# Two graph layers on eight cores: tile 0 of the first aggregation in fp32, x in one load, and six warm-up matmuls between two pieces of the projection

### What does this kernel compute?

```python
def reference(x, adj, L0_gnn_kernel, L1_gnn_W):
    x = _layernorm(x + _L0_gnn_ref(x, adj, L0_gnn_kernel), axis=-1)
    x = _layernorm(x + _L1_gnn_ref(x, adj, L1_gnn_W), axis=-1)
    return x

# _L0_gnn_ref
t = jnp.einsum('bnm,bmf->bnf', a, x)
out = jax.nn.relu(jnp.einsum('bnf,fd->bnd', t, kernel))
mask = (jnp.sum((x != 0).astype(jnp.float32), axis=-1, keepdims=True) > 0).astype(jnp.float32)
return out * mask

# _L1_gnn_ref
deg = jnp.sum(adj, axis=-1, keepdims=True)
agg = jnp.einsum('bij,bjf->bif', adj, x) / jnp.maximum(deg, EPS)
cat = jnp.concatenate([x, agg], axis=2)
return jax.nn.relu(jnp.einsum('bnf,of->bno', cat, W))
```

### Which lines change?

Row tile 0 of the first aggregation is done as eight fp32 matmuls on the unscaled `adj_in` and `y` (`aggregate_plain`), needing neither a scale nor the two fp16 parts. Its ReLU and mask go through ScalarE (`relu_first`), and its x is taken from `xt` by TensorE transposes (`transpose_x`), as is that of tile 1. The fp16 parts of adjacency tile 0, which the second layer still needs, are made last. `y_h` and `x_up` move from GpSimd to ScalarE. x comes in one load behind adjacency tile 4, not in three. The scales are made one column at a time. The projection of tile 0 for the second layer is split in two, and the warm-up matmuls are 20 instead of 16, with six more behind the first piece of the projection of y.

```diff
-    WARM_UPS = 16
+    WARM_UPS, FILLERS = 20, 6
...
-            def load_x(part):
-                first, end = X_PARTS[part]
-                sp.dma_start(x_in[:, first:end], x[:, first:end]).then_inc(x_loaded[part], 16)
-
             sp.dma_start(k_in[:], k0).then_inc(k_loaded, 16)
             for p in range(PIECES):
                 load_xt(p)
-            load_adj(0)
-            load_adj(1)
-            load_x(0)
-            load_adj(2)
+            for i in range(4):
+                load_adj(i)
             sp.dma_start(w_in[:], w1).then_inc(w_loaded, 16)
-            load_adj(3)
-            load_x(1)
             load_adj(4)
-            load_adj(5)
-            load_x(2)
-            load_adj(6)
-            load_adj(7)
+            sp.dma_start(x_in[:], x).then_inc(x_loaded, 16)
+            for i in range(5, T):
+                load_adj(i)
...
-
-            def y_high(p):
-                pool.wait_ge(ys_ready, 1)
-                pool.wait_ge(yf_ready[p], 1)
-                nc.gpsimd.tensor_scalar(y_h[:, pair(p), 0:F], y[:, pair(p)], y_s[:], 1.0, ALU.mult, ALU.mult).then_inc(yh_ready, 1)
+            nc.gpsimd.memset(y[:, :, F:F + 2], 1.0).then_inc(consts, 1)
+            nc.gpsimd.memset(col(eps0, 0), LN_EPS / X1_UP ** 2).then_inc(eps0_ready, 1)
 
...
-            def x_scaled(i):
-
-                nc.gpsimd.tensor_scalar(col(up, i), col(scale, OF_ADJ[i]), y_s[:], 1.0, ALU.mult, ALU.mult).then_inc(up_ready, 1)
-                pool.wait_ge(x_loaded[X_PART_OF[i]], 16)
-                pool.wait_ge(up_ready, i + 1)
-                nc.gpsimd.tensor_scalar(x_up[:, i], x_in[:, i], col(up, i), 1.0, ALU.mult, ALU.mult).then_inc(xup_ready, 1)
+                nc.gpsimd.tensor_scalar(adj_h[:, i], adj_in[:, i], col(scale, i), 1.0, ALU.mult, ALU.mult).then_inc(adjh_ready, 1)
+
+            def units(i):
+
+                nc.gpsimd.tensor_scalar(col(up, i), col(scale, i), y_s[:], 1.0, ALU.mult, ALU.mult).then_inc(up_ready, 1)
+                pool.wait_ge(up_ready, i)
                 nc.gpsimd.tensor_scalar(col(eps0, i), col(up, i), col(up, i), LN_EPS / X1_UP ** 2, ALU.mult, ALU.mult).then_inc(eps0_ready, 1)
 
             def norm0(i):
@@ -201,18 +184,23 @@
                 pool.wait_ge(less_ready, i + 1)
                 nc.gpsimd.tensor_scalar(x1[:, i], pre0[:, i], col(less_mean, i), rstd[:, 0, i:i + 1], ALU.add, ALU.mult).then_inc(x1_ready, 1)
 
-            y_high(0)
-            y_high(1)
+            pool.wait_ge(ys_ready, 1)
+            adj_high(1)
+            units(1)
+            adj_high(2)
+            units(2)
+            adj_high(3)
+            norm0(0)
+            units(3)
+            norm0(1)
+            adj_high(4)
+            units(4)
+            norm0(2)
+            for i in range(5, T):
+                adj_high(i)
+                units(i)
+                norm0(i - 2)
             adj_high(0)
-            y_high(2)
-            y_high(3)
-            x_scaled(0)
-            adj_high(1)
-            x_scaled(1)
-            for i in range(2, T):
-                adj_high(i)
-                x_scaled(i)
-                norm0(i - 2)
             norm0(T - 2)
             norm0(T - 1)
...
+            def aggregate_plain(first, end):
+
                 if first == 0:
-                    pe.wait_ge(adjh_ready, i + 1)
-                    if i == 2:
-                        pe.wait_ge(masked_ready, 1)
-                    if i >= 3:
-                        pe.wait_ge(pre0_ready, i - 2)
-                        pe.wait_ge(deg_kept_ready, i - 2)
+                    pe.wait_ge(adj_loaded[0], 16)
                 for k in range(first, end):
-                    if i == 0 and k % PER == 0:
+                    if k % PER == 0:
+                        pe.wait_ge(yf_ready[k // PER], 1)
+                    last = nc.tensor.matmul(agg_ps[0][:, 0:F + 1], adj_block(adj_in, 0, k), y[:, k, 0:F + 1], start=(k == 0), stop=(k == T - 1))
+                if end == T:
+                    last.then_inc(agg0_done, 1)
...
+            def transpose_x(i):
+
+                pe.wait_ge(yl_ready, 3 + i)
+                for k in range(FT):
+                    last = nc.tensor.transpose(tr_ps[i][:, k * P:(k + 1) * P], xt_in[:, i // PER, k, i % PER * P:(i % PER + 1) * P], ident[:])
+                last.then_inc(xtr_done, 1)
+
...
                     nc.tensor.matmul(uz_ps[i % 2][:], x1t_l[:, i, k], w_h[:, k], start=False, stop=False)
+
+            def project_uz_low(i):
                 if i == 0:
                     pe.wait_ge(wl_ready, 1)
                 for k in range(FT):
...
+            def project_uz(i):
+                project_uz_high(i)
+                project_uz_low(i)
+
+            def warm_up(n):
+                for _ in range(n):
+                    nc.tensor.matmul(agg_ps[2][:, 0:2 * P], warm[:, 0:P], warm[:], start=True, stop=True)
+
             pe.wait_ge(warm_ready, 1)
-            for _ in range(WARM_UPS):
-                nc.tensor.matmul(agg_ps[2][:, 0:2 * P], warm[:, 0:P], warm[:], start=True, stop=True)
+            warm_up(WARM_UPS)
             pe.wait_ge(k_loaded, 16)
             project_y(0)
             pe.wait_ge(ident_ready, 1)
             pe.wait_ge(k_mag_ready, 1)
             nc.tensor.transpose(k_ps[0:1, 0:P], k_mag[:], ident[:]).then_inc(k_top_done, 1)
+            warm_up(FILLERS)
             project_y(1)
 
-            pe.wait_ge(consts, 7)
...
+
+            aggregate_plain(0, 4)
+            sum_magnitudes(1, mag_ready[1])
+            aggregate_plain(4, T)
+            sum_magnitudes(2, mag_ready[2], before=1)
             high_y_high(1)
             high_y_low(1)
             low_y_high(1)
-            sum_magnitudes(WA3)
+            sum_magnitudes(3, mag_ready[3], before=2)
+            transpose_x(0)
+            transpose_x(1)
             high_y_high(2)
             high_y_low(2)
+            low_y_high(2)
+            sum_magnitudes(OF_W, w_mag_ready, before=3)
+            high_y_high(3)
             transpose_x1(0)
-            low_y_high(2)
-            for i in range(3, T):
-                if i + 1 < T:
-                    sum_magnitudes(i + 1)
+            high_y_low(3)
+            sum_magnitudes(4, mag_ready[4], before=OF_W)
+            low_y_high(3)
+            transpose_x1(1)
+            project_uz_high(0)
+            high_y_high(4)
+            sum_magnitudes(5, mag_ready[5], before=4)
+            project_uz_low(0)
+            project_uz(1)
+            high_y_low(4)
+            transpose_x1(2)
+            low_y_high(4)
+            for i in range(5, T):
+
+                c = (i + 1) % T
+                sum_magnitudes(c, mag_ready[c], before=i)
                 high_y_high(i)
                 project_uz(i - 3)
                 high_y_low(i)
...
+            def y_high(p):
+                if p == 0:
+                    act.wait_ge(ys_ready, 1)
+                act.wait_ge(yf_ready[p], 1)
+                nc.scalar.activation(y_h[:, pair(p), 0:F], y[:, pair(p), 0:F], ACT.Copy, scale=y_s[:]).then_inc(yh_ready, 1)
+
+            def relu_first():
+                act.wait_ge(kept0_ready, 1)
+                act.wait_ge(agg0_done, 1)
+                nc.scalar.activation(rel0[:], agg_ps[0][:, 0:F], ACT.Relu, scale=kept0[:]).then_inc(rel0_ready, 1)
+
+            def x_scaled(i):
+
+                act.wait_ge(up_ready, i)
+                if i == 1:
+                    act.wait_ge(xtr_done, 2)
+                else:
+                    act.wait_ge(x_loaded, 16)
+                source = tr_ps[1][:, 0:F] if i == 1 else x_in[:, i]
+                nc.scalar.activation(x_up[:, i], source, ACT.Copy, scale=col(up, i)).then_inc(xup_ready, 1)
...
             abs_x(3)
-            abs_adj(0)
+            for p in range(PIECES - 1):
+                y_high(p)
             abs_adj(1)
+            y_high(PIECES - 1)
             abs_adj(2)
+            relu_first()
+            abs_adj(3)
             abs_w()
-            abs_adj(3)
+            x_scaled(1)
+            abs_adj(4)
             root(0, 0)
+            root(0, 1)
+            x_scaled(2)
+            x1t_high(0)
             w_high()
-            abs_adj(4)
-            x1t_high(0)
-            root(0, 1)
-            for i in range(3, T):
+            abs_adj(5)
+            x1t_high(1)
+            x_scaled(3)
+            root(0, 2)
+            take_z(0)
+            take_u(0)
+            for i in range(4, T):
+                if i < T - 1:
+                    abs_adj((i + 2) % T)
                 root(0, i - 1)
-                if i + 2 < T:
-                    abs_adj(i + 2)
                 take_z(i - 3)
                 x1t_high(i - 2)
+                x_scaled(i)
                 take_u(i - 3)
...
+            def add_x_first():
+                dve.wait_ge(xtr_done, 1)
+                dve.wait_ge(rel0_ready, 1)
+                nc.vector.tensor_tensor(pre0[:, 0], rel0[:], tr_ps[0][:, 0:F], ALU.add).then_inc(pre0_first, 1)
+
...
```

(164 more changed lines are left out.)

13 lines of the change are left out of this document (2 added, 11 removed).

### Where does the old version spend its time?

How to read it: one execution, slowest core, us unless ns; L and a number is a source line. 1 busy time by engine, 2 the same in 40 slices (tenths; PEclk the granted TensorE clock), 3 DMA queues, 4 the chain that set the end, 5 groups by cost and what they waited for, 6 DMA issues and landing times.

```text
span 81.1 us, 1546 instructions; the slowest of 8 cores (80.1 to 81.1 us)
## 1 busy us (share of the span) xinstructions
PE 71.4 (88%) x560; PEld 55.6 (69%) x560; DVE 52.6 (65%) x153; ACT 29.1 (36%) x70; POOL 33.5 (41%) x57
## 2 busy tenths in 40 slices
PE   4999999148999999979999999999999999999600
PEld 3677787105778877548686868866868888889500
DVE  0031245997487997789979682815322999697870
ACT  6136756690010922648471514232512111111110
POOL 5000006799999999999987902020000000000000
PEclk9999999965569999999999999999999999999985
DMA  1897999998898000000000000000000000080202
GB/s 20 282 188 222 344 372 370 284 109 217 333 408 325 24 0 0 0 12 4 0 0 0 4 0 8 0 0 0 0 0 0 0 8 0 0 259 34 95 34 96
DMA packets 3031, 8.22 MB, mean 101 GB/s; under 512 B 336, under 2 KB 592, under 8 KB 3024
## 3 DMA queue, kind: packets, MB, share of 16 engines
q1 hardware_dynamic: 3024, 8.13, 32.5%
HBM read 7.08 MB, written 1.05 MB: 100 GB/s over the span
## 4 chain that ended last, share of the span: by engine, by line
PE 59%; POOL 19%; issue 12%; DVE 5%; ACT 1%; POOLq 0%; DVEq 0%
POOL adj_h L189 6%; PE agg_ps L293 5%; PE agg_ps L294 5%; PE agg_ps L295 5%; POOL y_h L185 5%; PE agg_ps L339 4%; PE agg_ps L276 4%; PE agg_ps L271 4%; PE uz_ps L329 4%; PE uz_ps L334 4%; PE uz_ps L330 4%; PE uz_ps L225 4%; PE agg_ps L265 3%; POOL up L193 3%; POOL x_up L196 3%
## 5 line engine op out<-in xcount | busy, mean ns | idle before, releaser
L434 ACT ACTIVATE std<-moments,eps 128x1 f32<-128x1 f32 x16 | 4.7, 295 | 29.4 <-DVE moments L533 29.4
L265 PE MATMUL agg_ps<-y_h,adj_h 128*128 128x257 f16 x64 | 9.9, 295 | 3.2 <-POOL adj_h L189 1.8
L511 DVE SCALAR_TENSOR_TENSOR adj_l<-adj_in,scale,adj_h 128x1024 f16<-128x1024 f32 x8 | 10.6, 1326 | 3.0 <-POOL adj_h L189 3.0
L294 PE MATMUL agg_ps<-z_l,adj_h 128*128 128x256 f16 x40 | 10.9, 273 | 0.0
L293 PE MATMUL agg_ps<-z_h,adj_h 128*128 128x256 f16 x40 | 10.9, 273 | 0.0
L295 PE MATMUL agg_ps<-z_h,adj_l 128*128 128x256 f16 x40 | 10.9, 273 | 0.0
L196 POOL TENSOR_SCALAR x_up<-x_in,up 128x256 f32<-128x256 f32 x8 | 9.8, 1228 | 1.3 <-POOL up L193 1.3
L189 POOL TENSOR_SCALAR adj_h<-adj_in,scale 128x1024 f16<-128x1024 f32 x8 | 9.0, 1119 | 1.3 <-DVE scale L497 1.3
L276 PE MATMUL agg_ps<-y_h,adj_l 128*128 128x257 f16 x64 | 9.3, 292 | 0.0
L415 ACT ACTIVATE adj_l<-adj_in 128x1024 bf16<-128x1024 f32 x8 | 8.4, 1049 | 2.4 <-DMA adj_in<-adjt 2.3
L265 PEld LDWEIGHTS agg_ps<-y_h,adj_h 128*128 128x128 f16 x64 | 5.8, 103 | 5.0 <-POOL y_h L185 2.2
(11 more groups left out here) (105 smaller groups left out, 142.7 us busy)
## 6 DMA issues: line engine op xcount, KB each, us to landing
adj_in<-adjt SPq DMA_DIRECT2D x8, 512.0 KB, 12.8
xt_in<-xt SPq DMA_DIRECT2D x4, 256.0 KB, 5.2
x_in<-x SPq DMA_DIRECT2D x2, 256.0 KB, 11.0
w_in<-w SPq DMA_DIRECT2D x1, 512.0 KB, 10.5
x_in<-x SPq DMA_DIRECT2D x1, 512.0 KB, 16.5
out<-res SPq DMA_DIRECT2D x1, 512.0 KB, 3.2
k_in<-k SPq DMA_DIRECT2D x1, 256.0 KB, 3.4
out<-res SPq DMA_DIRECT2D x1, 256.0 KB, 2.5
```

Of the source, the lines that this page charges most:

```text
L265: nc.tensor.matmul(agg_ps[i % 3][:, 0:F + 1], adj_block(adj_h, i, k), y_h[:, k, 0:F + 1], start=(k == 0), stop=False)
L294: nc.tensor.matmul(bank[:, 0:F], adj_block(adj_h, i, k), z_l[:, k], start=False, stop=False)
L511: nc.vector.scalar_tensor_tensor(adj_l[:, i], adj_in[:, i], col(scale, OF_ADJ[i]), adj_h[:, i], ALU.mult, ALU.subtract).then_inc(adjl_read ...
```

### How fast was the old version?

| what | us |
|---|---|
| median of 3 runs | 84.29 |
| lowest and highest run | 83.52, 85.05 |
| the profiled execution's own time | 82.89 |
| span of the profile, core 2 | 81.1 |
| TensorE matmul busy in that span | 71.4 (88%) |
| VectorE busy | 52.6 (65%) |
| GpSimd busy | 33.5 (41%) |
| ScalarE busy | 29.1 (36%) |

### What happened to the run time?

The edit saved 5.7% of the run time.

The changed kernel takes 79.01 us (78.81 to 81.32, 4 runs) against 83.91 us (83.40 to 85.05, 4 runs) of the kernel before: ratio 0.943, 95% interval 0.934 to 0.952. It is 4.9 us faster. The profiled execution took 78.91 us, with a span of 76.3 us (81.1 before).

A forecast was written before the change was run, and what follows sets the result against it. Until about 24 us GpSimd and its handovers, not TensorE, were taken as the bound: 4.0 us ahead at tile 1, less 0.6 for transposes and 0.3 for handovers, gave about 3.1 us, 84.29 to 81.2 us, range 79.0 to 83.0.

The forecast's parts named there:

- TensorE being freed of GpSimd's hand-overs in the first tiles: From the projection of y to about 24 us, TensorE waits less for GpSimd; tile 1 ends near 22 us, 4.0 us ahead.
- The fp32 tile: Tile 0 of the first aggregation in fp32 takes about 3.8 us, from 15.2 to 19.0 us, without waiting for a scale.
- adj_h of tile 1: GpSimd, freed of y_h and x_up, makes it during tile 0, near 19.2 us; tile 1 then ends near 22 us.
- The forecast's fear: Before tile 1, VectorE makes scale 1 only behind three y_low, so TensorE may stand idle; part of the 83.8 us case.
- The warm-ups: Ten more matmuls ahead of the first aggregation cost about 1.1 us, less where a higher clock halves them.
- New hand-overs on ScalarE and VectorE: Small handovers on engines that get y_h, x_up and the first ReLU take back perhaps 0.3 us.
- the two later stretches: Behind about 24 us TensorE is busy 4.00 of 4 and 16.00 of 16 us, so earlier gains should reach the end.
- the two transposes of x: TensorE's transposes of x for the first tiles take back about 0.6 us of the gain.
- The strongest rival of the forecast: TensorE idles before tiles 1 and 2, keeps the low clock, and ten warm-ups eat the gain: 83.8 us; no separate chance.

### Why was the prediction right, and where it was too small?

Forecast were 81.2 us, a gain of 3.1 us, from TensorE being freed of GpSimd's hand-overs in the first tiles. Measured were 79.01 us, a gain of 4.9 us: the mechanism was right and the sum too small. The time lies only 0.01 us inside the forecast range, which began at 79.0 us; that it lies inside at all is luck.

**The main cause.** Before, TensorE could not start the first aggregation without a chain of small steps on other engines (y's scale, the tile's scale, GpSimd's `adj_h` and `y_h`), and spent 11.6 us from the end of the projection to the end of tile 1. With tile 0 as eight fp32 matmuls on unscaled data it needs 7.0 us, as it has 3.7 us of work that waits for no scale, under which the first `adj_h` is made. The changed kernel with `y_h`, and `x_up` of tiles 2 to 7, put back on GpSimd still had a span 3.95 us shorter than the kernel before, of the 5.1 us of the whole change. Moving `y_h` and `x_up` to ScalarE alone, in the kernel before, gave 2.15 us. The two overlap by about 1.0 us (3.95 + 2.15 - 5.1), and beside the fp32 tile the relief is worth 1.15 us. The 3.95 us are not the fp32 tile's alone: that kernel also has the new order of work, x in one load and `y_l` read from PSUM.

**The fp32 tile: right.** It was put at 3.8 us, from 15.2 to 19.0 us, and took 3.7 us, from 14.89 us to the start of tile 1 at 18.64 us, without a wait.

**adj_h of tile 1: right, somewhat early.** It was expected at 19.2 us and came at 18.4 us, so that tile 1 ended at 21.47 us, not 22, and was 4.5 us ahead instead of 4.0. GpSimd made it as soon as the scale was there. The forecast's fear that the scale would come late behind three `y_l` did not come true: these took 0.75 us each and the scale was made at 16.94 us, right behind TensorE's sum of magnitudes. In the kernel before GpSimd had `y_h` to make as well. The Trainium skill says in "SBUF — State Buffer", section "Who interferes with whom", that a VectorE instruction with two inputs in SBUF contends with a GpSimd instruction that reads SBUF. The trace agrees: before, the two last `y_h` on GpSimd took 2.76 us together beside VectorE's `adj_l` and `y_l`, and the first two 1.36 us; on ScalarE three in a row take 0.65 us each. GpSimd's lines of the kernel before:

```profile
12.63 1.36 POOL L185 TENSOR_SCALAR y_h<-y,y_s 128x512 f16<-128x512 f32 x2 [10.69 <-DVE y_s L619]
...
15.79 2.76 POOL L185 TENSOR_SCALAR y_h<-y,y_s 128x512 f16<-128x512 f32 x2
18.53 0.69 POOL L193 TENSOR_SCALAR up<-scale,y_s 128x1 f32<-128x1 f32 x1
```

**The warm-ups: mis-sized.** Ten matmuls were charged with 1.1 us. At the 0.22 us each that the forecast started from they would have been 2.2 us, so 1.1 us was already the price at the full clock. Taking them out gave 0.65 us; taking out only the six behind the first piece of the projection gave 0.6 us. These stand on TensorE's path, while the four more at the start cost nothing that can be told.

**New hand-overs on ScalarE and VectorE: wrong.** 0.3 us was taken off for them. TensorE shows no wait from 11 us to the end of the first layer.

**What was missing in the sum.** The forecast stopped at tile 1 and gave nothing for later waits, since TensorE was busy throughout in the two later stretches that it went by. The stretch from 32 to 36 us, which it left aside, has TensorE busy 3.36 of 4 us. There TensorE waited 0.45 us for `x1t_l`, at the end of a chain through GpSimd's `adj_h` and VectorE's `adj_l`, and 0.18 us for a sum of magnitudes. That stretch (length, then busy PE) and TensorE's lines of the kernel before, core 2:

```profile
32.00:36.00 4.00, 3.36 (x26) 2.05 (x25) 3.18 (x10) 2.28 (x6) 3.83 (x6) 1.00 0.00 2
...
33.32 0.18 PE L248 MATMUL sum_ps<-mag,down 128*128 128x1 bf16 x1 [0.18 <-ACT adj_l L415]
...
34.93 0.39 PE L329 MATMUL uz_ps<-w_h,x1t_h 128*128 128x512 f16 x1 [0.45 <-DVE x1t_l L553]
```

Both waits are gone, and TensorE is 5.0 us ahead at the end of tile 4 (33.38 against 38.39 us) where it was 4.5 us ahead at the end of tile 1 and had paid 0.5 us for the two transposes of x since. So 1.0 us was won between the two points, 0.63 us of it these two waits. With the forecast's own terms: 4.5 us at tile 1 instead of 4.0, 0.5 us for the transposes instead of 0.6, nothing for hand-overs instead of 0.3, and 1.0 us won later instead of nothing make 5.0 us instead of 3.1.

**The clock: an effect, not the cause.** The strongest rival of the forecast was that TensorE stays idle before tiles 1 and 2 and keeps the low clock. It did not: the granted clock was 1.00 throughout the first layer. The fall to 0.63 (16 to 20 us) and 0.52 (20 to 24 us) in the kernel before followed TensorE's waits of 1.77 and 1.03 us. Filling those waits with matmuls on zeros kept the clock at 1.00 in the kernel before and won 0.2 us in the span, which may be nothing, and nothing in the 37.2 us from the projection to the second aggregation. The trace of the kernel before alone says the same: core 2 ended tile 1 12.5 us behind the end of its projection and core 0 11.3 us, with mean clocks of 0.942 and 0.969, and both began the second aggregation 37.2 to 37.3 us behind it. GpSimd's pace absorbed the slower clock. Where that pace was quicker, the clock did count: in the kernel before with `y_h` and `x_up` on ScalarE, the two cores that kept the full clock needed 34.6 us for the same way, the other four 34.9 to 35.15 us.

**Not settled.** No run adds the fp32 tile by itself or takes it alone out of the changed kernel. An estimate from the kernel before with `y_h` and `x_up` on ScalarE: its first fp16 matmul came 2.15 us behind the end of the projection, and two fp16 tiles at the full clock without another wait take 5.3 us more (2.66 us each), together 7.5 us against 7.0 us with the fp32 tile. So how much of the 4.6 us by which tile 1 ends earlier a better order of the small steps could have won without the fp32 tile is open. The one load of x was not tried apart either. With `x_up` on GpSimd it was waited for until 22.5 us and later; with `x_up` on ScalarE, whose first use of it is at 24.68 us, it was not, and this wait may be a good part of the 1.15 us of the relief. Nor was the new order of VectorE's and ScalarE's work, or `y_l` from PSUM, taken apart from the rest.

### What carries over to other kernels?

Where the bottleneck engine must wait for a scale, a split or another small chain before its first tile, try to give it a first tile in a form that needs none, even if that form has more work: here a kernel with 3.7 us of fp32 matmuls in place of 2.66 us of fp16 ones, and the order of work to match, was 3.95 us faster. When such a chain is removed, follow the bottleneck on to the point where it next waited, and add those waits to the sum. A low clock behind a wait is worth little by itself if another engine's chain sets the pace. Four more warm-up matmuls before the first load had landed cost nothing here that can be told, six behind it cost 0.6 us.

### What did the runs show of the hardware?

GpSimd instructions on one element a partition took 0.27 us alone and 1.12 to 1.23 us beside VectorE's `adj_l`, more than four times as long, though they move almost no data. VectorE's `y_l` (128x512) showed the other side, and that it matters where its inputs lie. One line of the kernel before (core 2), then two of the kernel before with `y_h` and `x_up` on ScalarE (core 2), all with two inputs in SBUF; then two lines of the changed kernel with `y_h` back on GpSimd (core 6), where `y_l` takes y from PSUM:

```profile
13.36 1.17 DVE L506 SCALAR_TENSOR_TENSOR y_l<-y,y_s,y_h 128x512 f16<-128x512 f32 x1 [0.83 <-POOL y_h L185]
...
13.57 0.75 DVE L512 SCALAR_TENSOR_TENSOR y_l<-y,y_s,y_h 128x512 f16<-128x512 f32 x1 [0.79 <-ACT y_h L419]
15.06 1.33 DVE L512 SCALAR_TENSOR_TENSOR y_l<-y,y_s,y_h 128x512 f16<-128x512 f32 x1
...
13.96 0.75 DVE L566 SCALAR_TENSOR_TENSOR y_l<-uz_ps,y_s,y_h 128x512 f16<-128x512 f32 x1 [0.24 <-POOL y_h L175]
13.23 2.03 POOL L175 TENSOR_SCALAR y_h<-y,y_s 128x512 f16<-128x512 f32 x3 [11.22 <-DVE y_s L696]
```

With both inputs in SBUF it took 1.17 us with GpSimd's `y_h` beside it, 1.33 us with GpSimd's `adj_h` beside it and 0.75 us while GpSimd was idle. With y from PSUM it took 0.75 us although GpSimd was at `y_h` all the while, and these three `y_h` took 0.68 us each.
